# The hidden product of a mixture-of-experts slot, as four 32-column products in the array's column quarters

**Trace summary.** The page is one execution under the profiler, slowest core; times in us unless marked ns, Lnnn a source line. Parts: engine busy times, 40 slices in busy tenths (PEclk is TensorE's granted clock), DMA queues, the critical chain, the costliest instruction groups (busy, mean ns, idle before and its releaser), DMA issues.

```text
span 597.0 us, 17830 instructions
## 1 busy us (share of the span) xinstructions
PE 528.8 (89%) x5674; PEld 451.5 (76%) x5675; DVE 332.8 (56%) x982; ACT 290.0 (49%) x704; POOL 167.7 (28%) x305
## 2 busy tenths in 40 slices
PE   6889889999999998660299999999999999999991
PEld 4557657786867776550289999999999999999980
DVE  5555685877777879756034444444444444444430
ACT  3477667587785865521034333443444444434330
POOL 3111230325232313577202222222222222222221
PEclk9899999999999999955599999999999999999997
DMA  6999991000001053469502222222222222222211
GB/s 203 339 333 333 333 365 46 3 2 1 3 3 38 2 179 127 135 230 373 211 25 36 35 36 35 35 37 37 41 35 37 42 35 35 35 35 35 35 19 18
DMA packets 49040, 58.83 MB, mean 99 GB/s; under 512 B 3030, under 2 KB 45535, under 8 KB 48866
## 3 DMA queue, kind: packets, MB, share of 16 engines
q1 hardware_dynamic: 40856, 48.22, 25.4%
q0 software_dynamic: 7152, 9.38, 9.7%
q10 hardware_dynamic: 986, 0.60, 0.4%
HBM read 28.60 MB, written 29.58 MB: 97 GB/s over the span
## 4 chain that ended last, share of the span: by engine, by line
PE 83%; DVE 5%; issue 3%; POOL 3%; DMA 2%; ACT 1%; SPq 0%; ACTq 0%; DVEq 0%; POOLq 0%
PE ps_s L979 24%; PE ring L989 22%; PE ring L838 5%; PE ring L869 5%; PE ring L898 5%; PE ring L883 4%; PE ring L823 3%; PE ring L916 2%; PE ring L906 2%; PE ps_s L860 2%; PE ring L927 2%; POOL routed_rows L610 2%; PE ring L965 1%; PE ring L816 1%; PE ring L940 1%
## 5 line engine op out<-in xcount | busy, mean ns | idle before, releaser
L979 PEld LDWEIGHTS ps_s<-oT,x 128*128 128x128 f32 x1248 | 147.4, 194 | 4.1 <-ACT probsT L766 1.3
L979 PE MATMUL ps_s<-oT,x 128*128 128x128 f32 x1248 | 147.9, 277 | 1.6 <-ACT oT L755 1.6
L989 PE MATMUL ring<-experts,probsT 128*128 x624 | 141.2, 379 | 0.8 <-DVE gates L1270 0.8
L635 POOL DMA_INDIRECT out_x<-onorm,slot_tok x39 | 65.9, 1688 | 234.5 <-DVE onorm L1272 234.5
L989 PEld LDWEIGHTS ring<-experts,probsT 128*128 128x128 f32 x624 | 115.5, 190 | 15.3 <-issue 1.2
L766 ACT ACTIVATE probsT<-ps_s,cols 128x128 f32<-128x128 f32 x312 | 101.8, 368 | 42.9 <-PE ring L989 30.7
L1251 DVE COPY x<-experts 128x512 f32 x156 | 64.6, 455 | 46.6 <-PE ps_s L979 45.5
L755 ACT ACTIVATE oT<-ring 128x256 f32<-128x256 f32 x39 | 15.0, 384 | 147.0 <-PE ring L965 147.0
L589 POOL TENSOR_SCALAR veps<-mv 128x1 f32<-128x1 f32 (+1 forms) x52 | 11.8, 227 | 159.2 <-DVE mv L1056 157.1
L704 ACT ACTIVATE probsT<-ring 128x512 f32<-128x512 f32 x64 | 34.8, 594 | 25.2 <-PE ring L869 25.0
L1085 DVE TENSOR_REDUCE smax<-ps_s 128x16 f32<-128x1024 f32 x32 | 38.4, 1201 | 13.2 <-PE ps_s L860 13.1
(11 more groups left out here) (149 smaller groups left out, 647.4 us busy)
## 6 DMA issues: line engine op xcount, KB each, us to landing
routed_rows<-empty SPq DMA_DIRECT2D x1, 17550.0 KB, 66.2
experts<-in_w SPq DMA_DIRECT2D x16, 1024.0 KB, 11.8
xn<-routed_rows SPq DMA_DIRECT2D x39, 130.0 KB, 2.1
x<-in_x SPq DMA_DIRECT2D x4, 512.0 KB, 7.8
out_x<-x SPq DMA_DIRECT2D x4, 512.0 KB, 3.2
experts<-in_mats SPq DMA_DIRECT2D x3, 512.0 KB, 6.5
b_rows<-in_vecs SPq DMA_DIRECT2D x1, 1024.0 KB, 10.0
experts<-in_mats SPq DMA_DIRECT2D x1, 768.0 KB, 5.5
```

What stands on the lines that cost most here:

```text
L635: pool.indirect_dma_start(out=out, out_offset=bass.IndirectOffsetOnAxis(ap=slot_tok[:, 0:1], axis=0), in_=ysb[:, :], in_offset=None, compu ...
L979: mm = pe.matmul(hidden_chunk(k), w1s[:, c, k * P:(k + 1) * P], xgT[:, c, :], start=(c == 0), stop=(c == C - 1))
L989: pe.matmul(ps_y[:, 0:D], hidT[:, k, :], experts[:, bass.ds(e * EW + (C * FF + k * D), D)], start=(k == 0), stop=(k == KF - 1)).then_inc(y ...
```

**Timings so far.**

| | us |
|---|---|
| time, median of 3 (lowest, highest) | 597.21 (596.97, 597.93) |
| the profiled execution's own time | 598.83 |
| its span | 597.0 |
| TensorE matmul busy | 528.8 (89%), 5674 instructions |
| TensorE weight load busy | 451.5 (76%), 5675 instructions |
| VectorE / ScalarE / GpSimd busy | 332.8 / 290.0 / 167.7 |
| share of the chain that ended last: TensorE | 83% |
| of it `hidden` L979 / `result` L989 | 24% / 22% |

**Reference program.**

```python
x = x + xcond0(layernorm(x), ctx);  x = x + ffn0(layernorm(x))
x = x + xcond1(layernorm(x), ctx);  x = x + moe(layernorm(x))

def moe(xf):                                   # T = 2048 tokens, D = 256, FF = 1024, 8 experts
    probs = softmax(xf @ Wr + br)
    topw, topi = top_k(probs, 2);  topw = softmax(topw)
    comb[t, topi[t]] = topw[t]
    h = gelu(einsum('td,edf->etf', xf, W1) + b1)
    eo = einsum('etf,efd->etd', h, W2) + b2
    return einsum('etd,te->td', eo, comb)
```

**Modification.**

`hidden` makes each product of 128 stationary columns as four products of 32 stationary columns. Each of them writes its own 32 PSUM partitions, and so uses its own quarter of the array's columns; all four read the same 128 moving columns. The program had 16 such matmuls for a slot and has 64. The order is chunk, contraction part, quarter. The signals stay where they were.

```diff
+COLS_OF_HIDDEN = P // 4
...
                     for c in range(C):
-                        mm = pe.matmul(hidden_chunk(k), w1s[:, c, k * P:(k + 1) * P], xgT[:, c, :],
-                                       start=(c == 0), stop=(c == C - 1))
+                        for part in range(0, P, COLS_OF_HIDDEN):
+                            at = slice(k * P + part, k * P + part + COLS_OF_HIDDEN)
+                            mm = pe.matmul(hidden_chunk(k)[part:part + COLS_OF_HIDDEN, :], w1s[:, c, at], xgT[:, c, :],
+                                           start=(c == 0), stop=(c == C - 1))
                     if k % QK == QK - 1:
                         mm.then_inc(hid_done, 1)
```

**Predicted.** It took TensorE as the slot loop's bound: 0.27 us for the quarters' pace plus 0.15 us for switching make 0.42 us x 39 slots = 16 us, so 614 us, range 596 to 650, with chance 0.84 of slower.

**After the run.** New time over old: 1.022, so slower.

| | before | after |
|---|---|---|
| time, median of 6, us | 597.57 | 611.07 |
| lowest, highest | 596.26, 601.85 | 608.57, 615.5 |
| ratio after / before, 95% interval | | 1.022 (1.0173 to 1.0268) |
| the profiled execution: time, span | 598.83, 597.0 | 610.53, 608.8 |

A forecast was written before the change was run, and what follows sets the result against it.

The forecast's parts named there:

- The sum: Slot loop: quarters' pace 0.27 us plus switching 0.15 us, 0.42 us a slot, 16 us over 39 slots.
- the larger of the two terms: Changed product: four quarters take 120 ns against 111.6 for one full-width instruction, 32 x 8.4 ns, 0.27 us a slot.
- a second term: Slot's transposes and second product: changing to quarters and back costs 0.15 us a slot.
- The bound: Slot loop: TensorE limits, busy for all of a 40 us stretch; a slot's chain takes 7.25 us, 39 times.
- Quarters overlap: Changed product: four quarters run side by side, as at L883 and L860; one after the other they would take 446 ns.
- their pace: Changed product: 128 columns stream in 107 ns, an unhidden 32-column load adds 13, so 120 ns for four quarters.
- Its two samples: L883, column quarters with 34 moving columns, 44 ns for four; L860, row quarters with 128, 137 ns for four.
- the rival in which column quarters go at 137 ns: Changed product at L860's pace: 32 x 26 ns and the switch, 0.98 us a slot, 635 us; no separate chance.
- The changes of width: Around a slot's changed product: to quarters and back costs 0.15 us a slot.
- The strongest case for the other side: Changed product: quarters overlap fully and hide 4.6 ns per full-width instruction, saving 6 us, 591.5 us; chance of faster 0.10.

**Why the prediction came out right, and where its steps were off.**

The prediction was 614 us, 16 us slower; 611.07 was measured, 13.5 us slower. The direction and the size hold. The sum was 0.42 us a slot and the trace shows 0.39. That they agree so closely is luck: the larger of the two terms, 0.27 us for the quarters' pace, had the wrong sign, and what made up for it was a second term at half its size and a cost that the prediction didn't have.

**The main cause.** In the loop over the 39 slots of 128 rows TensorE is never without work, so what a slot's products take is the time. Making the hidden product (a slot's first product) in column quarters changes the array's division twice a slot, and at each change the weight load that used to start 0.27 to 0.38 us before the end of the previous matmuls starts only 0.08 us before it. Besides, it uncovers the read of the slot's expert number into a register of TensorE. By the traces, of the 0.39 us a slot:

- the two changes of width, 0.28 us (11 us over 39 slots): what a slot of the changed kernel without the register read takes, 7.45 us, less 7.25 for the kernel before, plus the 0.08 that quarters save. Weight loads stand still for 0.33 us going in and 0.20 us coming out; part of that is hidden behind matmuls under way. In two kernels with half of the hidden product's chunks in quarters a pair of changes, in and out, came to 0.33 us. With quarters in every other one of the eight chunks, half as many quarters and four times the changes, the kernel took 652.07 us against 595.45 and lost 1.45 us a slot.
- the register read, 0.19 us (7 us over 39 slots): with it left out, and the second matrix at a fixed address, a slot fell from 7.64 to 7.45 us, and the kernel took 602.17 us against 596.37 for the kernel before.
- the quarters' own pace, -0.08 us: 3.49 us for the hidden product where all neighbours are quarters too, against 3.57 at full width.

Over 39 slots 0.39 us is 15.2 us; the measured difference is 13.5. In the two profiled executions the changed kernel reached the loop 2.9 us earlier, in a part that the diff leaves as it was; why isn't known.

**The bound: right.** The prediction had TensorE as the limit of the loop. It was busy for 40.00 of the 40 us from 400 to 440 us in both kernels, and no other engine hid the loss.

**Quarters overlap: right; their pace: wrong.** The prediction argued from products elsewhere in the kernel that quarters run side by side, and that a quarter's next weights are not hidden behind its own matmul, which would make 120 ns for four and cost 0.27 us a slot. Measured are 109 ns, which saves 0.08. Its two samples, 44 ns for four with 34 moving columns and 137 ns for four row quarters with 128, were stretches of 0.70 and 0.55 us, timed to the start of the next, full-width line. They contained that change of width, and dividing such a stretch by the number of its instructions charges the change to them. The trace of the kernel before shows it in the starts of single matmuls: inside the row-quarter stretches (L860) one group of four follows the other by 112 ns, and the next line starts 0.21 us after the last group; inside the column-quarter stretches (L883) it is 36 ns and 0.16 us (medians of 32 stretches each). Row quarters with 128 columns thus go at the pace of a full-width product too, and the rival in which column quarters go at 137 ns, 635 us, rested on the same reading. Besides, 44 less 28 ns is 16 ns for the weight load where the sum took 13; with 16 it would have been 617 us. The Trainium skill, "TensorE: Matmul & The Clock Gate", in "Packing small matmuls — row/col tiling", gives for a packed group about the duration of one matmul and 4 ns for each further tile. In this stream the four quarters of a group start 5 to 7 ns apart, but that doesn't lengthen it, as the next group starts 109 ns after the first.

**The changes of width: right in kind, too small.** Put at 0.15 us there and back, without a row for it, they take 0.28. The Trainium skill states it as "Mode switching requires drain", in "TensorEngine Tiling (Array Packing)", "Key Properties". The traces agree: with every other chunk of the hidden product in quarters the weight loads stood idle for 0.20 us at each of the four ways out, and with all of the slot's work in quarters there was no such stop.

**The register read: not foreseen.** TensorE reads the slot's expert number just ahead of the second product, and the prediction had nothing for it. The read is 0.30 us in the trace, and 0.91 us with the check, the address arithmetic and the waits that belong to it. In the kernel before, TensorE's sequencer begins it 1.88 us ahead of the second product's first weight load and is done 0.97 us before the load, so nothing waits. In the changed kernel it begins 0.96 us ahead and the load follows 0.05 us after its end: the load is 0.16 us late. With only the first four of the eight chunks in quarters, and so 16 full-width instructions between the quarters and the transposes, the lead was 1.85 us again and the stop was gone. With all of the slot's work in quarters the lead was 0.86 us and the stop 0.30 us. Leaving the read out of that kernel, with nothing else changed, ended the stop and took 0.25 us off a slot (7.63 to 7.38 us).

Why the lead shrinks is argued: the sequencer runs ahead of the array by a number of instructions, and a quarter instruction carries a quarter of the work. The Trainium skill, "TensorE: Matmul & The Clock Gate", opening table, gives the queue a depth of 64. As an estimate from that and 111.6 ns for a pair of load and matmul, 32 pairs are 3.6 us of cover at full width and 0.9 us in quarters. The trace is near that in quarters, with 0.96 us, and at full width has half of it, 1.88 us; the measured lead is the one to go by.

**The strongest case for the other side: half true.** It had the change save 6 us, because quarters overlap fully and save 4.6 ns for each full-width instruction. They do overlap fully and save 2.5 ns. With the slot's work all in quarters and the read left out, a slot took 7.38 us against 7.47 for the same work at full width with the read, which held nothing up there. But a single product in quarters among full-width neighbours pays for the changes with several times what it saves.

**What to carry to other kernels.**

Here splitting a product that already fills the array gained 2% of its stream (109.1 ns against 111.6), and each stretch of another width cost about 0.3 us in and out together: keep products of one division next to each other, and count the stretches, not the instructions. When you read the pace of a packed group from a trace, take it from a long stretch and not from one that begins or ends with a change of width. Cutting instructions shorter also takes cover from anything that the sequencer must wait for, such as a register read. Look for such a read among the sequencer's instructions in the trace: the views of busy engines call what it causes "issue".

**What the runs showed of the hardware.**

- Four 32-column float32 products with 128 moving columns each take 109 ns together, and one of 128 columns 111.6 ns. The weight loads of the quarters are wholly hidden, though all span the same 128 rows.
- The profile's label "ACT probsT L767" for the 0.33 us ahead of the changed product names no real wait. The load needs the first two gelus of the slot before; in the slot that starts at 415.52 us the second of them had ended at 413.71. A kernel with all of the slot's work in quarters has the same dependency and no such stop. The load started when the full-width matmuls before it were all but through, 0.08 us before their end.
- A read into a TensorE register took 0.30 us on the sequencer (0.60 us in one kernel) and 0.91 us with what belongs to it. It held up the weight loads by 0.15, 0.16 and 0.30 us in three kernels where quarters went shortly before it, and by nothing where the sequencer began it 1.85 us or more ahead of the load.
